# Two attention blocks on one core: the score product issued before the maxima product instead of behind it

### What is the reference?

```python
# x: (2, 256, 32, 32); 8 heads of 32 channels, 1024 positions
def block(x, Wq, Wk, Wv, bq, bk, bv, Wp, bp):       # x is (b, 256, 1024)
    xn = group_norm(x, G=32)
    q, k, v = (W @ xn + b for W, b in ((Wq, bq), (Wk, bk), (Wv, bv)))
    # per head, c = 32 channels, t and s = 1024 positions
    attn = softmax(einsum('bhct,bhcs->bhts', q, k) / sqrt(32), axis=-1)
    out = einsum('bhts,bhcs->bhct', attn, v)
    return x + Wp @ out + bp

x = block(x, *layer0)
x = block(x, *layer1)
```

### Which lines change?

In each half of each chunk the call of `score` stands before the loop that issues the pieces of `score_for_max`, and no longer behind it. No instruction is added or taken out, and the lists of the other engines stay as they were. In the last two heads of the last iteration there are no pieces for maxima, so the order there is the same.

```diff
                 for h in range(HEADS):
                     for c in range(CHUNKS):
                         for u in range(HALVES):
+                            score(i, h, c, u)
                             for ahead, k in max_pieces(first, h, c, u):
                                 if h + ahead < HEADS:
                                     score_for_max(i, h + ahead, k)
                                 elif not last:
                                     score_for_max(i + 1, h + ahead - HEADS, k)
-                            score(i, h, c, u)
                         for chunk in AV_AT.get(c, ()):
                             if chunk >= 0:
                                 times_values(i, h, chunk)
```

### Where does the old version spend its time?

How to read it: one execution, slowest core, us unless ns; L and a number is a source line. 1 busy time by engine, 2 the same in 40 slices (tenths; PEclk the granted TensorE clock), 3 DMA queues, 4 the chain that set the end, 5 groups by cost and what they waited for, 6 DMA issues and landing times.

```text
span 619.0 us, 12784 instructions
## 1 busy us (share of the span) xinstructions
PE 592.3 (96%) x4210; PEld 322.2 (52%) x4210; DVE 451.1 (73%) x774; ACT 348.3 (56%) x664; POOL 459.6 (74%) x226
## 2 busy tenths in 40 slices
PE   4979999999999999999998999999999999999997
PEld 3644544455655555455654555545565555544434
DVE  4486898577677889776676678877767788888634
ACT  3404566655566645855564455585556565566672
POOL 1604898598677987878768597779867798879892
PEclk9988999799999999999999899999999999999999
DMA  7530233302224321232322332321233432134002
GB/s 289 128 76 1 53 69 70 86 19 54 67 68 137 70 52 37 66 73 53 86 61 65 86 71 52 86 60 40 58 70 70 128 72 57 33 78 132 18 18 87
DMA packets 25236, 44.80 MB, mean 72 GB/s; under 512 B 5968, under 2 KB 16208, under 8 KB 25168
## 3 DMA queue, kind: packets, MB, share of 16 engines
q1 hardware_dynamic: 25168, 43.94, 28.3%
HBM read 4.33 MB, written 2.10 MB: 10 GB/s over the span
## 4 chain that ended last, share of the span: by engine, by line
PE 89%; ACT 4%; issue 3%; DVE 3%; DMA 1%; ACTq 0%; DVEq 0%
PE score_q L858 23%; PE acc L882 22%; PE score_t L841 18%; PE misc L911 14%; PE acc L900 5%; PE score_t L911 2%; ACT probs L581 2%; PE acc L911 1%; PE misc L868 1%; DVE max_part L635 1%; ACT v_next L542 1%; ACT xn_hi L542 1%; PE score_q L841 1%; PE acc L974 1%; DVE bn L683 1%
## 5 line engine op out<-in xcount | busy, mean ns | idle before, releaser
L635 DVE TENSOR_REDUCE max_part<-score_q 128x1 f32<-128x512 f32 x512 | 330.3, 680 | 128.5 <-PE score_q L858 125.7
L581 ACT ACTIVATE probs<-score_t 128x512 f32<-128x512 f32 x496 | 273.4, 597 | 178.7 <-PE score_t L841 174.7
L484 POOL TENSOR_TENSOR psums<-psums,probs 128x1024 f32<-128x1024 f32 x148 | 352.5, 2382 | 27.6 <-ACT probs L581 13.4
L858 PE MATMUL score_q<-k_stack,q_stack 96*128 96x512 f32 x512 | 226.3, 448 | 4.8 <-issue 2.8
L841 PE MATMUL score_t<-q_stack,k_stack 97*128 97x512 f32 x496 | 200.9, 408 | 5.7 <-ACT probs L581 5.5
L882 PE MATMUL acc<-probs,v_now 128*32 128x256 f32 x2048 | 164.9, 394 | 0.0
L484 POOL TENSOR_TENSOR psums<-probs 128x1024 f32<-128x1024 f32 x32 | 76.1, 2379 | 98.7 <-ACT probs L581 98.2
L858 PEld LDWEIGHTS score_q<-k_stack,q_stack 96*128 96x128 f32 x512 | 98.4, 193 | 82.7 <-DVE max_part L635 51.1
L841 PEld LDWEIGHTS score_t<-q_stack,k_stack 97*128 97x128 f32 x496 | 94.6, 192 | 33.3 <-ACT probs L581 19.9
L882 PEld LDWEIGHTS acc<-probs,v_now 128*32 128x32 f32 x2048 | 40.5, 108 | 90.5 <-issue 84.2
L655 DVE RECIPROCAL rden<-acc 128x128 f32<-128x128 f32 x62 | 58.5, 946 | 11.2 <-PE acc L900 11.2
(11 more groups left out here) (113 smaller groups left out, 399.9 us busy)
## 6 DMA issues: line engine op xcount, KB each, us to landing
q_stack<-qk_hi SPq DMA_DIRECT2D x64, 128.0 KB, 2.3
k_stack<-qk_hi SPq DMA_DIRECT2D x64, 128.0 KB, 2.3
attn<-head_out SPq DMA_DIRECT2D x124, 64.0 KB, 2.0
q_stack<-qk SPq DMA_DIRECT2D x32, 128.0 KB, 2.3
k_stack<-qk SPq DMA_DIRECT2D x32, 128.0 KB, 2.4
v_now<-v_next SPq DMA_DIRECT2D x6, 512.0 KB, 3.1
xs<-in_x SPq DMA_DIRECT2D x4, 512.0 KB, 6.0
probs<-in_w SPq DMA_DIRECT2D x4, 512.0 KB, 6.3
```

What stands on the lines that cost most here:

```text
L484: nc.gpsimd.tensor_tensor(total, probs[:, 0, :] if a == 1 else total, probs[:, a, :], ALU.add).then_inc(sum_done, 1)
L581: nc.scalar.activation(probs[:, c, HALF * u:HALF * u + HALF], score_bank(i, h, c, u)[:, :], ACT.Exp, scale=SCALE).then_inc(exp_done, 1)
L635: nc.vector.tensor_reduce(max_part[:, h % 2, k:k + 1], score_q[(UNITS * h + k) % MAXBANKS][:, :], AX_X, ALU.max, negate=True).then_inc(max ...
L858: nc.tensor.matmul(score_q[g % MAXBANKS][:, :], q_stack[0:PARTS, slot, P * c:P * c + P], k_stack[0:PARTS, slot, HALF * u:HALF * u + HALF], ...
```

### How fast was the old version?

| | |
|---|---|
| time, median of 3 runs | 618.53 us (618.2 to 620.8) |
| the profiled execution | 620.8 us, span 619.0 us |
| TensorE matmuls, busy | 592.3 us (96%) |
| VectorE, busy | 451.1 us (73%) |
| ScalarE, busy | 348.3 us (56%) |
| GpSimd, busy | 459.6 us (74%) |
| chain that ended last | TensorE 89%, ScalarE 4%, issue 3%, VectorE 3% |

### Did it help?

The kernel now needs 1.2% more time.

The changed kernel takes 626.42 us (median of 12 executions) against 618.00 us before (12 executions): ratio 1.0117, 95% interval 1.0086 to 1.015, so about 7 us slower. The forecast was 618.3 us with a range to 621.5.

A forecast was written before the change was run, and what follows sets the result against it. The prediction took TensorE's issue rate, 96% busy away from the ends, as the bound. From 618.5 us, at most 1.9 us of maxima waits saved against a similar VectorE loss, taken as -0.2, gave 618.3 us, range 615.5 to 621.5.

The forecast's parts named there:

- from one score product to the next, and from one maxima product to the next, the work stays the same: TensorE's cycle in a chunk: only the values product meets scores and maxima the other way round, by 0.23 us.
- a score product keeps its slack because the one before it also starts 0.23 us earlier: First score product waiting for the previous chunk's exponentials in its bank: starts at 310.79 instead of 311.13, slack kept.
- a score product behind a pair of exponentials had slack, 0.58 us: Exponential pair from 310.01 for 1.09 us: first half done about 310.55, score product starting at 311.13 us.
- The sizes: TensorE's chunk: 1.60 us between first maxima products, a score product 0.23 us behind a maxima product.
- VectorE's 1.36 us a chunk: VectorE's need per chunk, 2 x 0.68 us, under the 1.60 us period, keeping three banks of slack.
- The strongest way to the other side: Normalization and evacuation heads: waiting score product delays maxima, VectorE starves; 15 us, 633 us; slower by over 0.5% given 0.16.
- its smaller case, 622 us: The same path, a waiting score product starving VectorE, if only two heads do it: 622 us.
- the sum: Whole kernel: 618.5, minus at most 1.9 us of maxima waits, plus a similar loss from later VectorE; taken as -0.2.

### Why was the prediction wrong?

**What was measured.** With the score product ahead of the maxima product the kernel is 1.17% slower (interval 0.86% to 1.5%), about 7 us; the medians are 626.4 us against 618.0. The forecast was no change, 618.3 us.

**The main cause.** Each head is worked through in eight chunks. ScalarE takes its work in a fixed order, and between two exponentials stands its copy of the last head's output, which waits for a product that VectorE makes behind its reductions of maxima. The new order gives VectorE its maxima pieces 0.23 to 0.34 us later, so the product comes 0.23 us later, and the copy and the exponential behind it with it; and it asks TensorE for the next score product 0.34 us earlier. That score product needs the PSUM bank which the late exponential reads. Before, it was just in time in five of the eight heads concerned (in head 3 of the last iteration it went out 0.1 us after the exponential had ended, with a maxima product filling the wait) and already late by 0.4 to 0.7 us in the other three; now TensorE stands still for 0.4 to 0.5 us more in each of the eight by the time from one head's transpose of the maxima to the next, 3.7 us in all. With that copy moved behind one more exponential, and the new order kept, the kernel took 618.0 us, ratio 1.0011 to before. With VectorE's product one reduction later in the old order it took 646.8 us. With the new order in all heads but those eight it took 618.5 us.

**The second half is clock, and it comes with the stalls.** In head 2 of the first three iterations the new stall adds to a wait that was there, and TensorE is idle for 1.0 to 1.35 us at a stretch where it was 0.4 to 0.7 us. With the new order in these three heads alone the kernel took 626.4 us, with mean clocks of 0.967 to 0.978 in four executions; in its trace the granted clock fell from 1.00 to 0.50 (2.4 to 1.2 GHz) 2 us behind such a piece and stayed there for 10 us, which cost 4.6 us. In the changed kernel 11 of 26 executions had a mean clock below 0.980, of the kernel before none of 35; the medians of 0.981 and 0.988 are worth 3 to 4 us, at the 0.41 us for each 0.001 of clock by the kernel before and the 0.53 us by the changed one. With the copy moved, the new order had mean clocks of 0.983 to 0.992, where the kernel before has 0.980 to 0.991. Which piece of idle time brings a fall is not shown: of six pieces of 1.35 us in three traces one had a fall behind it, and the kernel before falls too, at about 113 and 257 us, behind three pieces of 0.40 to 0.46 us. The Trainium skill, in "TensorE: Matmul & The Clock Gate", section "A second HAM failure mode: psum-queue depth-cycling", tells of a kernel whose TensorE idles briefly between groups of matmuls often enough to swing between half and full clock. The traces agree for those two falls behind three short pieces; for the long pieces they show a fall behind one of six.

**Point by point.**

- That from one score product to the next, and from one maxima product to the next, the work stays the same: right. In chunks without the copy all spacings are as before, and in 22 of 30 heads the time is the same.
- That a score product keeps its slack because the one before it also starts 0.23 us earlier: this is the step that failed. It looked at two loops, TensorE with ScalarE and TensorE with VectorE, each by itself, and took the exponential to follow its score product. Behind the copy the exponential follows the copy. The new order shifts the two loops against each other, and there is a link between them, VectorE's product to ScalarE's copy. Its wait of 18.7 us stood on the page before, in the group of the copy; it went to 28.8 us, and TensorE paid 3.7 us for it.
- That a score product behind a pair of exponentials had slack, 0.58 us (first exponential done at about 310.55, score product at 311.13 us), and keeps it: true of a chunk without the copy, where it was 0.74 us before (550.17 and 550.91 us) and is 0.62 us now (548.24 and 548.86 us). In the chunk behind the copy it was 0.1 us before.
- The sizes: the first score product behind the product with the values moves up by 0.34 us, not 0.23, as the same rows had it (310.79 and 311.13 us), and the period of a chunk is 1.71 us, not 1.60. VectorE's 1.36 us a chunk is under both.
- The strongest way to the other side had the right direction and the wrong path: it let a waiting score product hold up the maxima. TensorE's wait for maxima stayed at 1.9 us, so VectorE did not hold it up. That its smaller case, 622 us, adds the 3.7 us that the stalls cost is chance.
- The clock was left out of the sum, at nothing and without a reason, and it was about half of the loss. The trace of before had three falls, at about 41 to 52, 113 to 120 and 338 to 345 us, so a term for it was due.

The Trainium skill says in "PSUM — Partial Sum Buffer", section "Engine vs sequencer instructions", that the queues of ScalarE and VectorE are strict first in, first out. The traces agree: no exponential passed the waiting copy, which sat 1.38 us in head 3 of the last iteration.

### What carries over to other kernels?

When one engine's order is turned, don't check only the loops that each other engine closes with it. Look also for handovers between the others (here a VectorE product that a ScalarE copy waits for), and reckon the slack in the very chunk where the handover stands, not in a quiet one. And where the granted clock already falls now and then, more idle time of TensorE can go with more falls, in some executions and not in others; here one fall cost 4.6 us, ten times the 0.48 us by which the stall in that head had grown. Compare kernels over many executions and at equal clock, since one trace of each here showed the slower kernel as the faster by 0.5 us.

### What did the runs show of the hardware that was not expected?

The same code with the same stall (1.35 us of idle TensorE in head 2) ran on at full clock in one iteration and fell to 0.50 for 10 us in another, in one execution of the kernel with the new order in these heads alone. Both pieces of 1.68 us, in the kernel with VectorE's product later, had a fall, and so had three pieces of 0.40 to 0.46 us within about 5 us in the kernel before. The mean clock of an execution took few values (0.980, 0.985, 0.988 and 0.991 for most of the kernel before), as would come of whole falls coming and going: its trace at 0.980 has about 24 us at 0.50, that at 0.985 about 17 us. What decides whether a fall comes, and why the kernel with three such heads had lower clocks than the one with all, stays open.
